# The last stage of a four-part network on one core: where the magnified h lies, when GpSimd works on x, and a division in two halves

**Profile.** One profiled execution on the slowest core, in us unless ns is written; L12 is line 12 of the kernel. 1 busy time (PEld: TensorE's weight loads), 2 busy tenths in 40 slices (PEclk: granted clock), 3 DMA queues, 4 the chain that ended last, 5 costly groups with the idle time before them and its releaser, 6 DMA issues. The chain is left out here.

```text
span 2483.2 us, 58168 instructions
## 1 busy us (share of the span) xinstructions
PE 2258.4 (91%) x16993; PEld 1551.9 (62%) x16993; DVE 1903.2 (77%) x4318; ACT 1624.1 (65%) x4586; POOL 1185.8 (48%) x2156
## 2 busy tenths in 40 slices
PE   5999999999999999998979659999999999978886
PEld 3777777777777777776646435555555555536565
DVE  6777877777877777775645468888888888849996
ACT  6666666666666666663423248878888888846665
POOL 4444444344444444445701255555565565426665
PEclk9999999999999999998989869999999999999998
DMA  9100000000000000000122100000000000000000
GB/s 273 40 1 0 0 0 0 0 0 0 0 0 0 0 0 0 0 1 28 48 70 74 51 8 8 5 6 6 4 6 6 4 6 6 1 1 13 18 18 20
DMA packets 55757, 44.92 MB, mean 18 GB/s; under 512 B 6592, under 2 KB 48768, under 8 KB 55680
## 3 DMA queue, kind: packets, MB, share of 16 engines
q1 hardware_dynamic: 48176, 29.58, 4.1%
q0 software_dynamic: 6016, 13.64, 1.8%
q10 hardware_dynamic: 1488, 0.74, 0.1%
HBM read 24.02 MB, written 19.92 MB: 18 GB/s over the span
## 5 line engine op out<-in xcount | busy, mean ns | idle before, releaser
L501 POOL TENSOR_TENSOR a_probs<-a_probs,a_rden 128x256 f32<-128x256 f32 (+1 forms) x512 | 412.3, 826 | 610.5 <-DVE a_rden L588 610.5
L434 ACT ACTIVATE a_probs<-a_masked,a_nmax 128x128 f32<-128x128 f32 (+1 forms) x1024 | 451.7, 447 | 3.6 <-DVE a_nmax L582 0.6
L1685 DVE TENSOR_REDUCE q_nmax<-ps 128x2 f32<-128x512 f32 x512 | 346.2, 688 | 65.8 <-PE ps L1294 63.7
L577 DVE TENSOR_TENSOR a_masked<-ps,a_mask 128x768 f32<-128x768 f32 x256 | 245.2, 958 | 145.4 <-PE ps L295 143.8
L420 ACT ACTIVATE a_qkT<-ps 128x512 f32<-128x512 f32 x256 | 151.8, 593 | 312.9 <-PE ps L285 312.9
L1448 ACT ACTIVATE gate_up<-ps 128x512 f32<-128x512 f32 x512 | 297.2, 605 | 52.2 <-PE ps L1319 44.1
L582 DVE TENSOR_REDUCE a_nmax<-a_masked 128x2 f32<-128x256 f32 (+1 forms) x512 | 259.2, 548 | 8.9
L295 PE MATMUL ps<-a_qkT 64*128 64x128 f32 (+1 forms) x2048 | 237.8, 351 | 2.4 <-ACT a_qkT L420 0.3
L1294 PE MATMUL ps<-pool_a 128*128 128x256 bf16 x1024 | 199.7, 277 | 43.6 <-DVE q_nmax L1685 34.2
L305 PE MATMUL ps<-ident,a_probs 128*128 128x128 f32 x1536 | 209.7, 273 | 0.9 <-POOL a_probs L501 0.9
L305 PEld LDWEIGHTS ps<-ident,a_probs 128*128 128x128 f32 x1536 | 183.6, 141 | 27.2 <-POOL a_probs L501 1.9
(11 more groups left out here) (287 smaller groups left out, 4842.6 us busy)
## 6 DMA issues: line engine op xcount, KB each, us to landing
sorted_x<-pool_a SPq DMA_DIRECT2D x5, 1024.0 KB, 9.5
e_x<-sorted_x SPq DMA_DIRECT2D x80, 64.0 KB, 1.8
sorted_y<-e_y POOLq DMA_DIRECT2D x40, 128.0 KB, 2.2
x_all<-in_x SPq DMA_DIRECT2D x8, 512.0 KB, 7.5
gate_up<-in_gate_up SPq DMA_DIRECT2D x1, 4096.0 KB, 15.7
out<-f_o SPq DMA_DIRECT2D x32, 128.0 KB, 1.8
sorted_x<-b_rows,slot POOLq DMA_INDIRECT x64
sorted_x<-pool_a SPq DMA_DIRECT2D x16, 64.0 KB, 1.5
```

The source lines that it names most:

```text
L434: e = act.activation(probs[:, c % 2, g, part], masked[:, c % 2, g, part], ACT.Exp, bias=nmax[:, c % 2, w, g:g + 1], accum_out=den[:, c % 2 ...
L501: g.tensor_tensor(part, part, spread(rden[:, c % 2, w, :], (w + 1) * P), ALU.mult).then_inc(p_ok, 1)
L577: v.tensor_tensor(masked[:, c % 2], b_s[:, :, 0:COLS], across(row, 2), ALU.add).then_inc(masked_ok, 1)
L1685: v.tensor_reduce(nmax[:, :, h], b_rows[h % 2].rearrange("p (w t) -> p w t", w=WIN), AX.X, ALU.max, negate=True).then_inc(max_ok, 1)
```

**Starting point.**

| What | Value |
|---|---|
| Time, median of 3 (lowest, highest) | 2484.46 us (2484.13, 2486.15) |
| Profiled execution: its time, its span | 2484.93 us, 2483.2 us |
| Busy share of the span: PE, DVE, ACT, POOL | 91%, 77%, 65%, 48% |
| Two multiplications of h in a row start at | 2302.41 and 2310.03 us |
| Multiplication of h; reduction for the scales of h | 0.88 us; 0.89 us |
| Gate and up matmuls of a pair; silu | 2.60 us; 0.76 us |
| Magnification of h; of x | 0.79 us; 0.42 us |
| Rounding of h, each of two operations | 0.88, 0.89 us |
| GpSimd on 704 columns of h; on 256 of x | 1.39 us; 0.62 us |
| Copies of the turned h; last matmuls | 0.58 and 0.37 us; 1.60 us |

**Reference program.**

```python
def fp4_quant_dequant(x):                       # blocks of 16 along the row
    scale = max(max(abs(xb)) / 6.0, 1e-12)
    idx = searchsorted(_MID, abs(xb / scale))
    return _GRID[idx] * sign(xb) * scale        # grid 0 .5 1 1.5 2 3 4 6
def fp4_linear(x, w):
    return einsum('bsk,nk->bsn', fp4_quant_dequant(x), fp4_quant_dequant(w))
h = silu(fp4_linear(x, w_gate)) * fp4_linear(x, w_up)     # 128 -> 352
x = layernorm(x + fp4_linear(h, w_down))                  # 352 -> 128
```

**Change tried.** The buffer for the magnified h is gone; ScalarE writes it into the first 352 columns of the gate's two PSUM banks, after the silu of the next pair has read them. GpSimd's two x operations move behind the layer norm's small ones, and each is for a pair one later than before. The division of h becomes two operations of 352 columns. ScalarE magnifies x first in its step.

```diff
-        grid, step_of = sb("grid", [P, 2 * FF]), sb("step_of", [P, 2 * FF])
+        grid = sb("grid", [P, 2, FF])
...
+        step_of = b_gate[:, :, 0:FF]
...
                 def magnify_h(n):
                     act.wait_ge(ht_ok, n + 1)
-                    magnify(act, step_of[:], grid[:], hbig_ok)
+                    act.wait_ge(silu_ok, min(n + 2, N) if isinstance(n, int) else n + 2)
+                    magnify(act, step_of, grid[:], hbig_ok)
...
                 def step(n, q):                       # ScalarE
+                    if there(n, 3):
+                        magnify_x(n + 3)
                     if there(n, -2):
                         take_y(n - 2, q)
...
-                    if there(n, 3):
-                        magnify_x(n + 3)
                     if there(n, 1):
                         activate(n + 1, 1 - q)
                     magnify_h(n)
...
                 def divide_h(n, q):
                     g.wait_ge(hs_ok, n + 1)
                     wait(g, hq_ok, n)
-                    by_scale(g, grid[:], h[:, q, :], hs[:, q, 1, :]).then_inc(ht_ok, 1)
+                    by_scale(g, grid[:, 0, :], h[:, q, 0:FF], hs[:, q, 1, 0:HB // 2])
+                    by_scale(g, grid[:, 1, :], h[:, q, FF:2 * FF], hs[:, q, 1, HB // 2:HB]).then_inc(ht_ok, 1)
...
                         negate_mean(n - 2, q)         # step of GpSimd
-                    if there(n, 2):
-                        scale_x(n + 2, q)
-                    if there(n, 3):
-                        divide_x(n + 3, 1 - q)
                     divide_h(n, q)
                     if there(n, -2):
                         deviation(n - 2, q)
+                    if there(n, 3):
+                        scale_x(n + 3, 1 - q)
+                    if there(n, 4):
+                        divide_x(n + 4, q)
...
                 divide_x(2, 0)                        # GpSimd ahead of its steps
+                scale_x(2, 0)
+                divide_x(3, 1)
                 over_pairs(g, step)
...
-                    round_by(v, Chain(v, chain_h, times(v, n, STEPS) + SCALE_STEPS), grid[:], step_of[:], grid_ok)
+                    round_by(v, Chain(v, chain_h, times(v, n, STEPS) + SCALE_STEPS), grid[:], step_of, grid_ok)
```

More of the change, by code:

```diff
@@ L1958, in scale_h @@
                     wait(g, hT_ps, n)
-                    by_scale(g, hq[:].rearrange("p j f -> p (j f)"), grid[:], hs[:, q, 0, :]).then_inc(hq_ok, 1)
+                    by_scale(g, hq[:].rearrange("p j f -> p (j f)"), grid[:].rearrange("p j f -> p (j f)"), hs[:, q, 0, :]).then_inc(hq_ok, 1)
                 def negate_mean(n, q):
```

**Outcome.** New time over old: 0.9974, so close to no change.

The changed kernel takes 2479.77 us (median of 15 runs, 2475.66 to 2482.30), the kernel before, run beside it, 2486.18 us (2483.30 to 2489.47). The ratio is 0.9974 with a 95% interval of 0.9967 to 0.9982: about 6.4 us, or 0.26%, faster. The profiled execution of the changed kernel took 2476.34 us, with a span of 2474.5 us.

The account below looks back on a forecast made before the run. The prediction took VectorE to bound the last stage, partly by waiting for GpSimd. A gain of 0.36 us a step over some 30 steps gave 11 us, so about 2473.5 us, range 2466 to 2481.

Parts of the forecast that it names:

- VectorE bounds the last stage: Last stage: VectorE is busy 57.20 of 60 us, and its steps follow each other every 7.62 us.
- its small operations are held until GpSimd's running one is done: VectorE's small operations on the scales of h and x seem to wait, inside the instruction, for GpSimd's running operation to end.
- 0.41 was forecast: Scales of h: without GpSimd's x work beside them, their two small operations save 0.26 + 0.15 = 0.41 us a step.
- the halved division brings nothing: Scales of x: one small operation may slip between the division's halves, but the second waits for the other half; counted as nothing.
- the path around it is 7.1 us: Path around the division: multiplication 0.88, matmuls 2.60, silu 0.76, magnification 0.79, rounding 1.77, handovers some 0.3 us; 7.1 us in all.
- 0.36 us over some 30 steps: Last stage: the gain per step that the forecast multiplied by some 30 steps to get 11 us.
- the rounding of h might be held by GpSimd's x work: Rounding, one operand in SBUF, held: 1.24 us more, 0.41 less a step, 25 us, 2509 us; chance of slower 0.08.

**Why the kernel got faster, and by less than forecast.**

**The main cause.** In the kernel before, VectorE set the step of the last stage, and part of its busy time was waiting for GpSimd. The change took 0.86 us of that off each step, but only 0.29 us arrived (7.64 to 7.35 us), because a loop through TensorE and ScalarE, hidden until then, closes at 7.32 to 7.40 us: gate and up matmuls, silu, magnification, copies of the turned h, last matmuls, and four fillers (matmuls that only keep TensorE busy). VectorE spends 0.46 us of what it gained waiting for the magnified h. Of the remaining 0.11 us, 0.08 is lost overlap: the rounding of h used to start 0.08 us before the rounding of x ended (at 2308.30, against 2307.96 + 0.42), and now starts behind the wait. Two runs show the change of limit. With one filler matmul in place of four, the changed kernel fell to 7.05 us a step and to 0.9942 of the time before, while the same cut in the kernel before left it unchanged (1.0008, 0.9998 to 1.0018).

**That VectorE bounds the last stage, and that its small operations are held until GpSimd's running one is done: right.** With the x work moved, the two operations on the scales of h take 0.186 us each in place of 0.454 and 0.341: 0.42 us, where 0.41 was forecast. The Trainium skill's page "SBUF — State Buffer", section "Who interferes with whom", describes an exclusive lock on a port pair that the two engines share, for the whole instruction; the trace agrees: in the kernel before the held operations end within 0.05 us of GpSimd's (2304.73 after 2304.69, 2307.10 after 2307.07).

**That the halved division brings nothing: wrong.** The order was foreseen, as one small x operation slips in between the halves and the next waits for the other half, but the gain was put at nothing. With the whole change the two take 0.454 and 0.423 us in place of 1.139 and 0.175, 0.437 us less. Between two kernels that differ by the halves alone it is 0.35 us (0.454 and 0.423 in place of 1.052 and 0.175) or 0.36 (0.536 and 0.422 in place of 1.139 and 0.175). The kernel before with the halves alone reached 0.9965 (0.9953 to 0.9977), and the changed kernel without them 0.9967 (0.9955 to 0.9979). Either part alone brings the time of the whole change, and what more VectorE is relieved goes into waiting. The next limit is not the same in both. Without the halves it is the same loop, with the same steps of 7.32 and 7.40 us. With the halves alone, steps of 7.40 and 7.48 us close over the scales, the division, the magnification and the rounding of h: in a step of its trace the magnification starts 0.03 us after the division's end, and the rounding 0.03 us after the magnification's. ScalarE's new order was part of each kernel with the x work moved and was not run by itself; the halves alone, without it, bring the same time.

**That the path around it is 7.1 us: the term that failed.** The forecast closed this path over the multiplication of h, the gate and up matmuls, silu, magnification and rounding, with some 0.3 us for all handovers. The path that closes first goes over TensorE's own order. The last matmuls (1.60 us) and four fillers stand ahead of the gate and up matmuls, which started 0.49 us after the multiplication's end. With one filler in place of four they started 0.05 us after it, and the step was 7.05 us, about what the forecast had. The wait that the PSUM place needs was not counted either. Put alone into the kernel before, in one run, it moved the magnification from 0.10 us ahead of the silu's end to 0.09 us behind it, and made the last two steps 7.32 and 7.31 us long in place of 7.12 and 7.11. The Trainium skill's page "ScalarE: Activation LUTs", section "What ACT_TABLE_LOAD costs", says that back-to-back ACTIVATEs overlap by about 93 ns, which agrees with the 0.10 us. So a step gained 0.29 us and not 0.36, and the last three steps lost 0.2 us each, which the forecast had not seen.

**The sum.** The forecast was 11 us, 0.36 us over some 30 steps; no working was given for the 0.36, which lies below the 0.41 us counted for VectorE. In the profiled runs, 26 steady steps gave 7.6 us and the ends of the stage took back 0.7: 6.9 us, and the medians differ by 6.4. That the forecast came this near is partly luck, as its two misses pull in opposite directions: VectorE was relieved by 0.86 us and not 0.41, and with the path at 7.1 us that would have brought a step down by about 0.5 us (7.64 less 7.1, an estimate); the longer path took back what the forecast had left out.

**That the rounding of h might be held by GpSimd's x work, the strongest way to slower: it did not happen.** The reason given against it, that the multiplication with one operand in PSUM ran undisturbed beside GpSimd, held for the roundings too. The roundings of h take 0.891 us, as before, with one operand in PSUM. With both in SBUF and the rest of the change in place, the second took 1.32 us. The forecast also said that the trace of before has no large GpSimd operation beside such a rounding. The roundings of that stage have both operands in SBUF, and in the 29th step one of them, a rounding of x (0.42 us elsewhere), does stand beside the division of h and shows the hold:

```profile
2443.33 1.39 POOL L142 TENSOR_TENSOR f_grid<-f_h,f_hs 128x704 f32<-128x704 f32 x1
...
2443.69 1.31 DVE L136 SCALAR_TENSOR_TENSOR f_xgrid<-f_xstep,f_xgrid 128x256 f32<-128x256 f32 x1 [0.44 <-ACT f_xstep L130]
```

The same section of the page "SBUF — State Buffer" of the Trainium skill says that an operation with two SBUF inputs contends with GpSimd's reads, and that one with at most one, outside the modes that use two ports, does not; the roundings at 1.31 and 1.32 us and at 0.891 agree. The PSUM place thus does what it is for, but here it pays nothing: with the magnified h in SBUF and without the extra wait the kernel took 0.9972 of the time before (0.9961 to 0.9983), since 0.43 us more on VectorE only fills its wait.

**What to carry to other kernels.**

When one engine is busy all the time, add up the next loop before you price what relieves it, and close that loop over each engine's own order of instructions, fillers and idle-looking work included. If two measures relieve the same engine, each may bring the whole gain and both together no more. A busy engine may be waiting inside its instructions: a tiny operation whose length follows another engine's is the sign.

**What the runs showed of the hardware.**

- GpSimd is held in turn. Two of its operations on two columns for the layer norm went from 0.197 to 0.397 and from 0.699 to 0.847 us, now that each starts while VectorE's rounding of x, which has both operands in SBUF, is running. A third went from 0.372 to 0.194 us: it started beside that rounding before, and now starts beside one with an operand in PSUM.
- Between two GpSimd operations issued back to back (0.79 us each), VectorE's waiting small operation gets in: in the changed kernel it lasts 0.45 us on average, far less than the 1.53 us of the pair.
- A wait on the instruction just ahead on ScalarE cost 0.2 us a step where it lay on the path (7.12 and 7.11 to 7.32 and 7.31 us, in one run), though the two run in that order in any case.
- Of the fillers, one was enough in the steady steps: the granted clock stayed at 1.00 (2.4 GHz) in each 60 us stretch from 2260 to 2440. At the start of the stage, from 2200 to 2260, it was 0.89 with one filler in the changed kernel, as with four, but 0.80 with one filler in the kernel before, where four showed 0.89 (one execution each).
